# First attention of a four-layer network: the depthwise convolution of the values moves from 128x128 slices between regions to four batches of 32x32 TensorE tiles around the first regions

## The chip, the cores and the metric

The kernel runs on one core of a Trainium2 chip. The metric is the device time of one launch in microseconds (us), the median of several runs. One launch processes eight images, one after the other, and writes the whole output.

## The reference, cut to what matters

Four residual layers work on an image of 56 x 56 pixels and 256 channels, each on a group-normalised copy of its input. The change touches layer 0, a bi-level routing attention with 8 heads of 32 channels and 7 x 7 regions of 8 x 8 tokens. Each of a region's 64 queries attends to the tokens of the 4 most similar regions (256 keys) and takes the softmax over its best 32 keys. To the attention's output a depthwise 3x3 convolution of the values is added (the program's name for it is lepe), then an output projection follows:

```python
score, index = jax.lax.top_k(attn, k2)            # k2 = 256 // 8 = 32
...
out = jnp.einsum('bhnsk,bhnskd->bhnsd', a_g, v_sel)
...
lepe = jax.lax.conv_general_dilated(v, lepe_w, (1, 1), 'SAME', feature_group_count=C) + lepe_b[None, :, None, None]
out = out + lepe
out = jnp.einsum('bchw,oc->bohw', out, out_w) + out_b[None, :, None, None]
```

Layer 1 is a diffusion step with depthwise convolutions and five updates, layer 2 a window attention with a depthwise convolution of its own, layer 3 a 3x3 convolution with signs as weights. They stay as they are.

## The kernel before, in words

**The images.** Every engine has a loop over the eight images with the same stages in it: load and turn, normalise, project, first attention, output projection, layer 1, and so on. All data are 32-bit floats here, and the 256 channels stand as 128 partitions by 2 halves (index a). PSUM is one tensor, `bank`, of 8 banks of 512 columns.

**The first attention** goes region by region, r = 0 to 48, and within a region tile by tile, j = 0 to 3 (a tile is two heads of 64 queries by 256 keys). The work on one tile is a chain over the engines:

- SyncE gathers queries, keys and values of the chosen regions (`sp_gather0`, L452, L454, L458).
- TensorE computes the scores of region r + 2 into bank j (`score`, L601).
- ScalarE copies them to SBUF (`copy`, L1000).
- VectorE finds the best 32 of each row: four rounds of MAX8 (L1405) and MATCH_REPLACE8 (L1409) over the four tiles. It starts a region when all four tiles of its scores have been copied (L1400).
- ScalarE takes three exponentials (`exps`, L1006 to L1008), GpSimd subtracts what is not kept (L1615), TensorE transposes (`turn`, L611), ScalarE evacuates (`evac`, L1012), TensorE multiplies by the values (`values`, L618), VectorE normalises (`norm`, L1426), TensorE turns the result and adds what `att` holds of the convolution (`turn_out`, L629, L630), and ScalarE writes the sum back to `att` (`out_evac`, L1016).

The code of region 0 and of the first and last lap of eight regions is written out; the laps between are a loop. On each engine instructions run in the order in which they are written, so a ScalarE copy of scores waits for everything written ahead of it on ScalarE.

**The convolution before** is done for one row of seven regions (448 pixels) and one channel half at a time: 14 blocks per image, each of 9 matmuls that have a 128x128 diagonal matrix of tap weights (`diag`) stationary and the shifted, padded values (`VP0`) moving, all into bank 7 (`lepe`, L637). A 32-bit matmul shows as two MATMUL records, so a block is 18 records. ScalarE evacuates a block with one activation that adds the bias (`evac_lepe`, L1020). Block (row 0, half 0) stands ahead of the scores of region 0, block (0, 1) ahead of the scores of region 1, block (1, 0) inside region 0, and the later ones are cut in slices of 2 or 3 taps and put after tile 1 of each region (tables `SECOND_HALF`, `FIRST_HALF`). The last block ends in region 43.

**Layer 2 has the other form already.** `depthwise` in `pe_attend2` (L814) computes its convolution with 32x32 blocks of the diagonals: for each tap 16 matmuls, four row groups i by four column groups j, where column group j takes another stripe of the image and row group i writes bank base + i. Its results are evacuated by ScalarE (L976) for two of the row groups and by VectorE (L1336) for the other two, 8 instructions of 32 partitions each per batch and engine.

Of the kernel before, what the change touches and what calls it, by code (L numbers as in the profile page):

```python
# [16 lines left out]
P = 128  # L17
H = W = 56
# [4 lines left out]
TAPS = 9  # L23
# [17 lines left out]
SECOND_HALF = {1: range(0, 3), 2: range(3, 6), 3: range(6, 9)}  # L41
FIRST_HALF = {4: range(0, 2), 5: range(2, 4), 6: range(4, 6), 7: range(6, 8), 8: range(8, 9)}
# [54 lines left out]
def build_blocks(nc, x, w0_qkv, b0_qkv, w0_lepe, b0_lepe, w0_out, b0_out,  # L97
# [4 lines left out]
    with ExitStack() as ctx:  # L102
# [46 lines left out]
        lepe_w = sb("lepe_w", [P, 2, TAPS])  # L149
        dw2_w = sb("dw2_w", [P, 2, TAPS])  # L150
# [210 lines left out]
        lepe_mm = stage("lepe_mm", 2 * R0)  # L361
        lepe_evac = stage("lepe_evac", 2 * R0, 1)
# [233 lines left out]
        def pe_attend0(pe, img):  # L596
# [27 lines left out]
            def turn_out(r):  # L624

                pe.wait_ge(*o_norm.at(img, r + 1))
                pe.wait_ge(*lepe_evac.at(img, 2 * (r // R0) + 2))
                pe.sem_inc(passed, 1)
                pe.matmul(bank[:, 4, 2 * P:3 * P], lhsT=ident, rhs=att[:, :, bass.ds(r * TOK0, TOK0)], start=True, stop=False)  # L629
                pe.matmul(bank[:, 4, 2 * P:3 * P], lhsT=osb[:, :, :].rearrange("p j d -> p (j d)"), rhs=ident, start=False, stop=True).then_inc(o_turned.sem, 1)  # L630

            def lepe(row, a, taps, wait=True):

                if taps[0] == 0:
                    pe.wait_ge(*lepe_evac.at(img, 2 * row + a))
                for t in taps:
                    m = pe.matmul(bank[:, 7, 0:BLK[0]], lhsT=diag[:, t, a, :], rhs=region_view(VP0[:, a, t // 3:t // 3 + H, t % 3:t % 3 + W], 0, row),  # L637
                                  start=t == 0, stop=t == TAPS - 1)
                if taps[-1] == TAPS - 1:
                    m.then_inc(lepe_mm.sem, 1)  # L640

            def region(r, v, nth_next, nth, first=False, second=False, last=False, ahead=None):


                s = v % 2
                if not first:
                    values(r - 1, 1 - s, (v - 1) % VS, TILES - 1)
                if not first and not second:
                    turn_out(r - 2)
                if not last:  # L650
                    pe.wait_ge(*kq_in[s].at(img, 80 * nth_next))
                    for j in range(TILES):
                        score(r + 2, s, j)
                for j in range(TILES):
                    turn(r, j)
                    if j > 0:
                        if j == 1:
                            pe.wait_ge(*v_in[v].at(img, 64 * nth))
                        values(r, s, v, j - 1)
                    if j == 1 and ahead:  # L660
                        lepe(*ahead)

            def lap(i, first=False, last=False):

                for n in range(1, 2 * VS + 1):
                    if n in SECOND_HALF:
                        ahead = (i + 1, 1, SECOND_HALF[n])
                    else:
                        ahead = None if last else (i + 2, 0, FIRST_HALF[n])
                    region(2 * VS * i + n, n % VS, VS * i + n // 2 + 2, 2 * i + n // VS + 1, second=first and n == 1,  # L670
                           last=last and n >= 2 * VS - 1, ahead=ahead)
# [5 lines left out]
            lepe(0, 0, range(TAPS))  # L677
# [3 lines left out]
            lepe(0, 1, range(TAPS))  # L681
# [3 lines left out]
            region(0, 0, 2, 1, first=True, ahead=(1, 0, range(TAPS)))  # L685
# [309 lines left out]
        def act_attend0(act, img):  # L995
# [22 lines left out]
            def evac_lepe(row, a):  # L1018
                act.wait_ge(*lepe_mm.at(img, 2 * row + a + 1))
                act.activation(att[:, a, bass.ds(row * BLK[0], BLK[0])], bank[:, 7, 0:BLK[0]], ACT.Identity, bias=lepe_b[:, a:a + 1]).then_inc(lepe_evac.sem, 1)  # L1020

            def region(r, s, first=False, second=False, last=False, before_last=False):
                if not first:
                    evac(r - 1, TILES - 1)
                    if not before_last:
                        copy(r + 1, 1 - s, TILES - 1)
                if not first and not second:
                    out_evac(r - 2)
                for j in range(TILES):
                    exps(r, s, j)  # L1030
                    if j > 0:
                        evac(r, j - 1)
                        if not last:
                            copy(r + 2, s, j - 1)
# [5 lines left out]
            evac_lepe(0, 0)  # L1040
            for j in range(TILES):
                copy(0, 0, j, again=False)
            evac_lepe(0, 1)
            for j in range(TILES):
                copy(1, 1, j, again=False)
            region(0, 0, first=True)
            evac_lepe(1, 0)

            def lap(i, first=False, last=False):
                for n in range(1, 2 * VS + 1):  # L1050
                    region(2 * VS * i + n, n % 2, second=first and n == 1, last=last and n >= 2 * VS - 1, before_last=last and n == 2 * VS)
                    if n == max(SECOND_HALF):
                        evac_lepe(i + 1, 1)
                    if n == max(FIRST_HALF) and not last:
                        evac_lepe(i + 2, 0)
# [787 lines left out]
        def _(dve):  # L1843
# [10 lines left out]
            dve_bn(dve)  # L1854

# [91 lines left out]
```

## Time and profile before

| | |
|---|---|
| median of 3 runs | 15237.65 us (15236.96 to 15238.36) |
| the profiled execution | 15239.04 us, span in the trace 15237.4 us |
| busy: PE (TensorE matmuls) | 12828.3 us (84%) |
| busy: DVE (VectorE) | 9866.0 us (65%) |
| busy: ACT (ScalarE) | 5182.7 us (34%) |
| busy: POOL (GpSimd) | 4457.0 us (29%) |
| mean granted TensorE clock | 0.833 |

Times in rows are us from the start of the span unless marked ns. PE is TensorE's matmuls, PEld its weight loads, DVE is VectorE, ACT is ScalarE, SPq the DMA queue work of SyncE. Bracketed at a row's end stands how long the engine was idle before it and what released it; "issue" is idle time in which the engine waited for nothing that the profile shows. PEclk is the clock that the chip granted TensorE, 1.00 for 2.4 GHz and 0.50 for 1.2 GHz. The sharing of busy time is a mean over stages with different limits: the first attention of the first image runs from about 209 to 812 us, its output projection follows, then layer 1 up to about 1445 us.

### The profile page before, as it was taken

The page shows a single profiled execution, that of the slowest core. Times are in us where ns is not written, and L with a number is a line of the kernel's source. Part 1 is how long each engine was busy: PE and PEld are TensorE (multiplying, and loading weights), DVE is VectorE, ACT ScalarE, POOL GpSimd, SP SyncE. Part 2 cuts the span into 40 slices and gives each one's busy share as a digit, 9 for nine tenths or more (in the row PEclk, how much of TensorE's full clock was granted, in tenths as well). Part 3 has the DMA queues.
Part 4 walks back from the last instruction along what each step waited for, and adds up shares of the span by engine and source line. Part 5 has one row for each costly group of instructions (what it writes and reads, how often), then busy time and mean ns, then how long its engine had stood idle before and what let it go on. Part 6 is the DMA issues. An engine that isn't in the chain of part 4 may idle for free. (4 is left out here: it accounts for less than half of the span.)

```text
span 15237.4 us, 267690 instructions
## 1 busy us (share of the span) xinstructions
PE 12828.3 (84%) x73504; PEld 8581.6 (56%) x73504; DVE 9866.0 (65%) x27754; ACT 5182.7 (34%) x14275; POOL 4457.0 (29%) x5717
## 2 busy tenths in 40 slices
PE   6789987898779887798877989779897798977989
PEld 3466644766447664476644766447664476644766
DVE  5976359763597536975369753697537975279752
ACT  3622236222362224622146221462214622145221
POOL 1233312333123331233312333124331243312433
PEclk8789787997879978799787997879978799777997
DMA  2100321003210032100321003210132101321013
GB/s 72 50 3 16 97 58 50 1 19 95 59 49 1 22 92 60 48 1 26 90 60 46 0 27 89 62 45 0 32 85 62 43 0 35 82 64 42 0 36 83
DMA packets 1099129, 686.69 MB, mean 45 GB/s; under 512 B 583778, under 2 KB 1041650, under 8 KB 1098354
## 3 DMA queue, kind: packets, MB, share of 16 engines
q1 hardware_dynamic: 1032818, 574.39, 14.1%
q0 software_dynamic: 65536, 103.01, 2.4%
q8 instruction: 358, 5.87, 0.2%
q14 instruction: 417, 3.42, 0.1%
HBM read 496.89 MB, written 179.85 MB: 44 GB/s over the span
## 5 line engine op out<-in xcount | busy, mean ns | idle before, releaser
L1409 DVE MATCH_REPLACE8 scratch<-scratch 128x256 f32<-128x256 f32 x6272 | 2496.5, 411 | 0.0
L1405 DVE MAX8 scratch<-scratch 128x8 f32<-128x256 f32 x6272 | 2186.2, 412 | 171.4 <-ACT scratch L1000 171.0
L1615 POOL TENSOR_TENSOR scratch<-scratch 128x256 f32<-128x256 f32 x1568 | 1138.6, 726 | 3778.1 <-ACT scratch L1008 3778.1
L611 PE MATMUL bank<-mat,scratch 128*128 128x128 f32 x3136 | 862.6, 368 | 1204.2 <-POOL scratch L1615 1063.7
L611 PEld LDWEIGHTS bank<-mat,scratch 128*128 128x128 f32 x3136 | 433.8, 177 | 1833.5 <-issue 1379.3
L637 PE MATMUL bank<-vpad,diag 128*128 (+1 forms) x2016 | 1432.4, 868 | 7.4 <-ACT scratch L935 7.4
L1558 DVE TENSOR_TENSOR scratch<-scratch,bank 128x2240 f32<-128x2240 f32 x448 | 1112.7, 2484 | 273.6 <-ACT scratch L1112 155.9
L500 POOL DMA_DIRECT2D scratch<-v_dram x2048 | 1062.3, 519 | 743.4 <-issue 343.3
L1012 ACT ACTIVATE scratch<-bank 128x256 f32<-128x256 f32 x1568 | 597.9, 381 | 1161.4 <-PE bank L611 1114.9
L835 PEld LDWEIGHTS bank<-scratch 98*128 98x128 f32 x4096 | 884.5, 328 | 166.2 <-issue 166.2
L835 PE MATMUL bank<-scratch 98*128 98x49 f32 x4096 | 924.8, 412 | 29.2 <-issue 18.5
L618 PE MATMUL bank<-scratch 128*64 128x32 f32 x12544 | 817.6, 259 | 88.1 <-ACT scratch L1012 61.5
L1242 DVE TENSOR_SCALAR scratch<-bank,bias 128x392 f32<-128x392 f32 (+1 forms) x360 | 231.4, 652 | 996.9 <-PE bank L572 985.3
L618 PEld LDWEIGHTS bank<-scratch 128*64 128x64 f32 x12544 | 634.8, 171 | 424.9 <-issue 298.1
L880 PE MATMUL bank<-vpad,w3s 128*128 (+1 forms) x4032 | 796.6, 358 | 91.8 <-ACT vpad L990 91.8
L1551 DVE TENSOR_TENSOR scratch<-scratch,xnp 128x1120 f32<-128x1120 f32 x224 | 406.0, 1852 | 699.8 <-ACT scratch L1116 699.8
L637 PEld LDWEIGHTS bank<-vpad,diag 128*128 128x128 f32 x2016 | 557.9, 299 | 497.0 <-issue 474.8
L716 PE MATMUL bank<-xnp,diag 128*128 (+1 forms) x4032 | 794.0, 356 | 40.1 <-ACT xnp L911 40.1
L716 PEld LDWEIGHTS bank<-xnp,diag 128*128 128x128 f32 x4032 | 770.9, 191 | 44.2 <-ACT xnp L911 40.8
L1112 ACT ACTIVATE scratch<-bank 128x448 f32<-128x448 f32 x336 | 182.6, 543 | 1801.3 <-PE bank L759 1801.3
L1007 ACT ACTIVATE scratch<-scratch 128x256 f32<-128x256 f32 x1568 | 784.8, 501 | 0.0
L1008 ACT ACTIVATE scratch<-scratch 128x256 f32<-128x256 f32 x1568 | 782.6, 499 | 0.0
(229 smaller groups left out, 24273.9 us busy)
## 6 DMA issues: line engine op xcount, KB each, us to landing
scratch<-k_dram SPq DMA_DIRECT2D x1568, 64.0 KB, 1.8
scratch<-v_dram SPq DMA_DIRECT2D x1568, 64.0 KB, 2.1
scratch<-v_dram POOLq DMA_DIRECT2D x2048, 49.0 KB, 2.3
scratch<-k_dram SPq DMA_DIRECT2D x1024, 49.0 KB, 2.1
diag_g<-k_dram SPq DMA_DIRECT2D x1024, 49.0 KB, 2.1
scratch<-in_x SPq DMA_DIRECT2D x63, 448.0 KB, 8.2
q_dram<-scratch SPq DMA_DIRECT2D x56, 448.0 KB, 2.5
k_dram<-scratch SPq DMA_DIRECT2D x56, 448.0 KB, 3.2
```

The source lines that it names most:

```text
L500: pool.dma_start(v2g[TOK2 * (t % 2):TOK2 * (t % 2) + TOK2, s, i, t // 2], v2_dram[bass.ds(ids[i * TOPK + t], 1)].rearrange("r t c -> (r t) ...
L611: t = pe.transpose(bank[:, 4, c * P:(c + 1) * P], ee[:, j, c * P:(c + 1) * P], ident)
L618: m = pe.matmul(bank[64 * a:64 * a + 64, 5 + s, j * HD:(j + 1) * HD], lhsT=pt[:, j % 2, c, a * 64:a * 64 + 64], rhs=vg[:, v, c, a * P + 32 ...
L637: m = pe.matmul(bank[:, 7, 0:BLK[0]], lhsT=diag[:, t, a, :], rhs=region_view(VP0[:, a, t // 3:t // 3 + H, t % 3:t % 3 + W], 0, row), start ...
L716: m = pe.matmul(bank[:, 2 + which, q * E1:(q + 1) * E1], lhsT=d[:, t, q, :], rhs=xnp[:, q, bass.ds(c.n * ROWS1 + t // 3, ROWS1), t % 3:t % ...
L835: m = pe.matmul(bank[:, 4 + s, (2 * a + i) * TOK2:(2 * a + i + 1) * TOK2], lhsT=v2g[0:HK2, v, i, c, a * P:(a + 1) * P], rhs=pt2[0:HK2, s, ...
L880: m = pe.matmul(bank[:, b + o, 0:CHUNK], lhsT=w3s[:, t, q, o::2], rhs=parts[k][:, q, bass.ds(8 * g + t // 3, 8), t % 3:t % 3 + W], start=n ...
L1007: act.activation(er[:, j, :], rem[:, s, j, :], ACT.Exp, bias=nmax[:, s, j:j + 1])
L1405: dve.max(best[:, s, j, 8 * k:8 * k + 8], src[:, j]).then_inc(step, 1)
L1409: dve.match_replace(rem[:, s, j], best[:, s, j, 8 * k:8 * k + 8], src[:, j], REMOVED).then_inc(step, 1)
L1558: m = dve.tensor_tensor(prod[p], coef[p], bank[:, p, 0:A1].unsqueeze(1).to_broadcast([P, TERMS, A1]), ALU.mult)
L1615: pool.tensor_tensor(ee[:, j, :], ee[:, j, :], er[:, j, :], ALU.subtract).then_inc(kept.sem, 1)
```

## The change

All 14 blocks of an image are computed in four batches, one per channel half and part of the image. Batch n has half a = n // 2 and part n % 2: part 0 is region rows 0 to 3, part 1 region rows 4 to 6. For each of 9 taps there are 16 (part 0) or 12 (part 1) matmuls of 32x32 tiles with 448 columns; row group i takes channels 32i to 32i + 31 and writes bank 4 + i, column group j takes region row 4 * part + j and writes partitions 32j to 32j + 31. All four batches use the same banks 4 to 7, so batch n waits until batch n - 1 has been evacuated. Batch 0 stands ahead of the scores of region 0, batch 1 ahead of those of region 1, batch 2 behind them, batch 3 inside region 0 behind the scores of region 2, and TensorE then waits for its evacuation, since banks 4 to 6 are also those of the attention. ScalarE evacuates each batch with 16 or 12 activations of 32 partitions by 448 columns: batch 0 ahead of the copies of region 0, batch 1 ahead of those of region 1, batch 2 ahead of region 0's exponentials, batch 3 behind the exponentials of tile 0. The bias is laid out once at the start by 16 small VectorE copies (`lepe_bs`). Nothing of the convolution is left between the regions, and `turn_out` no longer waits for it.

The diff, cut to what is used below:

```diff
@@ pe_attend0
             def turn_out(r):
 
                 pe.wait_ge(*o_norm.at(img, r + 1))
-                pe.wait_ge(*lepe_evac.at(img, 2 * (r // R0) + 2))
-                pe.sem_inc(passed, 1)
...
-            def lepe(row, a, taps, wait=True):
-
-                if taps[0] == 0:
-                    pe.wait_ge(*lepe_evac.at(img, 2 * row + a))
-                for t in taps:
-                    m = pe.matmul(bank[:, 7, 0:BLK[0]], lhsT=diag[:, t, a, :], rhs=region_view(VP0[:, a, t // 3:t // 3 + H, t % 3:t % 3 + W], 0, row),
-                                  start=t == 0, stop=t == TAPS - 1)
...
+            def lepe(n):
+
+                a, part = n // 2, n % 2
+                if n > 0:
+                    pe.wait_ge(*lepe_evac.at(img, n))
+                    pe.sem_inc(passed, 1)
+                for t in range(TAPS):
+                    for i in range(4):
+                        g = slice(32 * i, 32 * i + 32)
+                        for j in range(4 - part):
+                            m = pe.matmul(bank[32 * j:32 * j + 32, 4 + i, 0:BLK[0]], lhsT=diag[g, t, a, g],
+                                          rhs=region_view(VP0[g, a, t // 3:t // 3 + H, t % 3:t % 3 + W], 0, 4 * part + j), start=t == 0, stop=t == TAPS - 1)
+                m.then_inc(lepe_mm.sem, 1)
...
                     for j in range(TILES):
                         score(r + 2, s, j)
+                if first:
+                    lepe(3)
+                    pe.wait_ge(*lepe_evac.at(img, 4))
+                    pe.sem_inc(passed, 1)
                 for j in range(TILES):
                     turn(r, j)
...
-                    if j == 1 and ahead:
-                        lepe(*ahead)
...
-            lepe(0, 0, range(TAPS))
+            lepe(0)
             pe.wait_ge(*kq_in[0].at(img, 80))
             for j in range(TILES):
                 score(0, 0, j)
-            lepe(0, 1, range(TAPS))
+            lepe(1)
             pe.wait_ge(*kq_in[1].at(img, 80))
             for j in range(TILES):
                 score(1, 1, j)
-            region(0, 0, 2, 1, first=True, ahead=(1, 0, range(TAPS)))
+            lepe(2)
+            region(0, 0, 2, 1, first=True)
@@ act_attend0
-            def evac_lepe(row, a):
-                act.wait_ge(*lepe_mm.at(img, 2 * row + a + 1))
-                act.activation(att[:, a, bass.ds(row * BLK[0], BLK[0])], bank[:, 7, 0:BLK[0]], ACT.Identity, bias=lepe_b[:, a:a + 1]).then_inc(lepe_evac.sem, 1)
+            def evac_lepe(n):
+
+                a, part = n // 2, n % 2
+                act.wait_ge(*lepe_mm.at(img, n + 1))
+                for i in range(4):
+                    for j in range(4 - part):
+                        m = act.activation(att[32 * i:32 * i + 32, a, (4 * part + j) * BLK[0]:(4 * part + j + 1) * BLK[0]],
+                                           bank[32 * j:32 * j + 32, 4 + i, 0:BLK[0]], ACT.Identity, bias=lepe_bs[32 * j:32 * j + 32, a, i:i + 1])
+                m.then_inc(lepe_evac.sem, 1)
...
                     exps(r, s, j)
+                    if first and j == 0:
+                        evac_lepe(3)
...
@@ vector, once at the start
             dve_bn(dve)
+            for i in range(4):
+                for j in range(4):
+                    dve.tensor_copy(lepe_bs[32 * j:32 * j + 32, :, i], lepe_b[32 * i:32 * i + 32, :])
```

What stands on TensorE's queue from the end of the projection to region 0's first transposes, before (L637 is the convolution, L601 the scores, L611 the transposes, L618 the values, and one MATMUL here is one of the program's; the other rows are waits and registers):

```order
L675 REGISTER_ALU
L635 REGISTER_ALU
L637 MATMUL bank<-vpad,diag 128x448 x9
L678 ISA
...
L601 MATMUL bank<-scratch 64x256 x2
L635 REGISTER_ALU
L637 MATMUL bank<-vpad,diag 128x448 x9
L682 ISA
...
L601 MATMUL bank<-scratch 64x256 x2
L609 ISA
L611 MATMUL bank<-mat,scratch 128x128 x4
```

Two blocks of 9 matmuls stand ahead of region 0's first transpose. The same stretch with the change (L639 is the convolution, L600 the scores, L610 the transposes; L633 is the wait for the evacuation of the batch ahead, L657 the step behind the wait for the last one):

```order
L674 REGISTER_ALU
L639 MATMUL bank<-vpad,diag 32x448 x144
...
L600 MATMUL bank<-scratch 64x256 x2
L639 MATMUL bank<-vpad,diag 32x448 x108
...
L633 REGISTER_ALU
L639 MATMUL bank<-vpad,diag 32x448 x144
...
L633 REGISTER_ALU
L639 MATMUL bank<-vpad,diag 32x448 x108
L657 REGISTER_ALU
L608 ISA
L610 MATMUL bank<-mat,scratch 128x128 x4
```

Ahead of the first transpose there are now 504 small matmuls in four groups.

What stands on ScalarE's queue at the same place before (L1020 evacuates the convolution, L1000 copies scores, L1006 to L1008 are the exponentials of a tile):

```order
L1020 ACTIVATE att<-bank,small 128x448
L999 ISA
L1000 ACTIVATE scratch<-bank 128x256
...
L1020 ACTIVATE att<-bank,small 128x448
L999 REGISTER_ALU
L1000 ACTIVATE scratch<-bank 128x256
...
L1006 ACT_TABLE_LOAD
L1006 ACTIVATE scratch<-scratch 128x32
L1007 ACTIVATE scratch<-scratch 128x256
L1008 ACTIVATE scratch<-scratch 128x256
```

One activation of the convolution stands ahead of each region's copies. The same stretch with the change (L1024 evacuates the convolution):

```order
L1024 ACTIVATE att<-bank,lepe_bs 32x448
L1024 ACTIVATE att<-bank,lepe_bs 32x448 x15
L999 ISA
L1000 ACTIVATE scratch<-bank 128x256
...
L1024 ACTIVATE att<-bank,lepe_bs 32x448 x11
...
L1024 ACTIVATE att<-bank,lepe_bs 32x448 x15
L1006 ACT_TABLE_LOAD
L1006 ACTIVATE scratch<-scratch 128x32
L1007 ACTIVATE scratch<-scratch 128x256
L1008 ACTIVATE scratch<-scratch 128x256
L1021 REGISTER_ALU
```

Ahead of region 0's copies of scores stand 16 activations where one stood, ahead of region 1's copies 12 more, ahead of the first exponential 16 more, and behind the first tile's exponentials the last 12.

## Rows read from the trace of the kernel before

**Rows 1.** Of the page, part 5 (costliest groups): the steps of a tile and the convolution.

```profile
L1409 DVE MATCH_REPLACE8 scratch<-scratch 128x256 f32<-128x256 f32 x6272 | 2496.5, 411 | 0.0
L1405 DVE MAX8 scratch<-scratch 128x8 f32<-128x256 f32 x6272 | 2186.2, 412 | 171.4 <-ACT scratch L1000 171.0
L1615 POOL TENSOR_TENSOR scratch<-scratch 128x256 f32<-128x256 f32 x1568 | 1138.6, 726 | 3778.1 <-ACT scratch L1008 3778.1
L611 PE MATMUL bank<-mat,scratch 128*128 128x128 f32 x3136 | 862.6, 368 | 1204.2 <-POOL scratch L1615 1063.7
...
L637 PE MATMUL bank<-vpad,diag 128*128 (+1 forms) x2016 | 1432.4, 868 | 7.4 <-ACT scratch L935 7.4
```

**Rows 2.** Busy time in stretches: length, PE, PEld, DVE, ACT, POOL (instructions), PEclk, DMA share, GB/s.

```profile
200.00:250.00 50.00, 40.80 (x163) 19.45 (x161) 24.05 (x99) 15.71 (x42) 4.07 (x6) 0.86 0.29 82
250.00:300.00 50.00, 35.70 (x288) 20.09 (x286) 49.37 (x212) 31.64 (x110) 12.15 (x17) 0.80 0.18 53
...
700.00:750.00 50.00, 36.38 (x278) 20.48 (x278) 50.00 (x217) 30.05 (x103) 11.62 (x16) 0.73 0.17 49
750.00:800.00 50.00, 30.39 (x232) 18.41 (x232) 50.00 (x217) 31.55 (x109) 12.72 (x18) 0.59 0.10 29
```

**Rows 3.** Timeline of VectorE around regions 0 to 2 (start, duration, what).

```profile
222.69 1.49 DVE L1405 MAX8 scratch<-scratch 128x8 f32<-128x256 f32 x4 [15.81 <-ACT scratch L1000]
...
234.37 1.40 DVE L1405 MAX8 scratch<-scratch 128x8 f32<-128x256 f32 x4
...
250.63 1.41 DVE L1405 MAX8 scratch<-scratch 128x8 f32<-128x256 f32 x4 [4.57 <-ACT scratch L1000]
```

**Rows 4.** Timeline of TensorE's matmuls, same stretch.

```profile
209.11 7.33 PE L637 MATMUL bank<-vpad,diag 128*128 128x448 f32 x18 [0.91 <-ACT scratch L935]
220.18 1.45 PE L601 MATMUL bank<-scratch 32*64 32x256 f32 x16 [3.74 <-DMA scratch<-k_dram]
221.56 9.68 PE L637 MATMUL bank<-vpad,diag 128*128 128x448 f32 x18
```

**Rows 5.** Timeline of ScalarE, same stretch.

```profile
221.34 1.21 ACT L1000 ACTIVATE scratch<-bank 128x256 f32<-128x256 f32 x4 [3.85 <-PE bank L601]
231.28 0.63 ACT L1020 ACTIVATE att<-bank,small 128x448 f32<-128x448 f32 x1 [8.73 <-PE bank L637]
231.86 1.21 ACT L1000 ACTIVATE scratch<-bank 128x256 f32<-128x256 f32 x4
233.09 1.28 ACT L1006 ACT_TABLE_LOAD   x1
234.50 0.32 ACT L1006 ACTIVATE scratch<-scratch 128x32 f32<-128x32 f32 x1
...
235.22 0.49 ACT L1008 ACTIVATE scratch<-scratch 128x256 f32<-128x256 f32 x1
...
237.31 0.38 ACT L1012 ACTIVATE scratch<-bank 128x256 f32<-128x256 f32 x1 [0.50 <-PE bank L611]
237.59 0.38 ACT L1000 ACTIVATE scratch<-bank 128x256 f32<-128x256 f32 x1
```

**Rows 6.** Timeline of ScalarE: evacuations of layer 2's batches in the first image.

```profile
1560.19 3.99 ACT L976 ACTIVATE att<-bank 32x392 f32<-32x392 f32 x8 [8.49 <-PE bank L814]
1568.02 3.99 ACT L976 ACTIVATE att<-bank 32x392 f32<-32x392 f32 x8 [3.83 <-PE bank L814]
```

**Rows 7.** Timeline of TensorE: layer 2's batches in the second image.

```profile
3446.51 15.37 PE L814 MATMUL bank<-vpad,diag 32*32 32x392 f32 x575
3467.70 17.63 PE L814 MATMUL bank<-vpad,diag 32*32 32x392 f32 x576 [5.82 <-issue]
```

**Rows 8.** Busy time in two stretches of those batches.

```profile
3451.00:3456.00 5.00, 5.00 (x211) 4.11 (x203) 1.37 (x3) 1.38 (x3) 2.11 (x4) 1.00 0.15 23
3466.00:3471.00 5.00, 3.30 (x81) 1.84 (x94) 0.51 (x1) 0.00 (x0) 3.88 (x9) 0.50 0.96 229
```

**Rows 9.** Timeline of VectorE in the start of the program.

```profile
72.12 0.16 DVE L1459 TENSOR_TENSOR bnc<-bns 128x2 f32<-128x2 f32 x1
```

More of the change, by code:

```diff
@@ L39 @@
 LAPS = (REG0 - 1) // (2 * VS)
-SECOND_HALF = {1: range(0, 3), 2: range(3, 6), 3: range(6, 9)}
-FIRST_HALF = {4: range(0, 2), 5: range(2, 4), 6: range(4, 6), 7: range(6, 8), 8: range(8, 9)}
 REMOVED = -1.0e30
@@ L149, in build_blocks @@
         lepe_w = sb("lepe_w", [P, 2, TAPS])
+        lepe_bs = sb("lepe_bs", [P, 2, 4])
         dw2_w = sb("dw2_w", [P, 2, TAPS])
@@ L360, in build_blocks @@
         o_evac = stage("o_evac", REG0, 2)
-        lepe_mm = stage("lepe_mm", 2 * R0)
-        lepe_evac = stage("lepe_evac", 2 * R0, 1)
+        lepe_mm = stage("lepe_mm", 4)
+        lepe_evac = stage("lepe_evac", 4)
         hid_mm = stage("hid_mm", 1)
@@ L626, in turn_out, with region @@
                 pe.wait_ge(*o_norm.at(img, r + 1))
-                pe.wait_ge(*lepe_evac.at(img, 2 * (r // R0) + 2))
-                pe.sem_inc(passed, 1)
                 pe.matmul(bank[:, 4, 2 * P:3 * P], lhsT=ident, rhs=att[:, :, bass.ds(r * TOK0, TOK0)], start=True, stop=False)
                 pe.matmul(bank[:, 4, 2 * P:3 * P], lhsT=osb[:, :, :].rearrange("p j d -> p (j d)"), rhs=ident, start=False, stop=True).then_inc(o_turned.sem, 1)
-            def lepe(row, a, taps, wait=True):
-                if taps[0] == 0:
-                    pe.wait_ge(*lepe_evac.at(img, 2 * row + a))
-                for t in taps:
-                    m = pe.matmul(bank[:, 7, 0:BLK[0]], lhsT=diag[:, t, a, :], rhs=region_view(VP0[:, a, t // 3:t // 3 + H, t % 3:t % 3 + W], 0, row),
-                                  start=t == 0, stop=t == TAPS - 1)
-                if taps[-1] == TAPS - 1:
-                    m.then_inc(lepe_mm.sem, 1)
-            def region(r, v, nth_next, nth, first=False, second=False, last=False, ahead=None):
+            def lepe(n):
[10 more added lines that the diff above has]
+                m.then_inc(lepe_mm.sem, 1)
+            def region(r, v, nth_next, nth, first=False, second=False, last=False):
                 s = v % 2
@@ L659, in region @@
                         values(r, s, v, j - 1)
-                    if j == 1 and ahead:
-                        lepe(*ahead)
             def lap(i, first=False, last=False):
                 for n in range(1, 2 * VS + 1):
[L666 to L669, printed above, removed]
                     region(2 * VS * i + n, n % VS, VS * i + n // 2 + 2, 2 * i + n // VS + 1, second=first and n == 1,
-                           last=last and n >= 2 * VS - 1, ahead=ahead)
+                           last=last and n >= 2 * VS - 1)
             pe.wait_ge(*diag_made[0].at(img, 1))
@@ L1039, in act_attend0 @@
             act.wait_ge(*v_out[0].at(img, 16 * R0))
-            evac_lepe(0, 0)
+            evac_lepe(0)
             for j in range(TILES):
                 copy(0, 0, j, again=False)
-            evac_lepe(0, 1)
+            evac_lepe(1)
             for j in range(TILES):
                 copy(1, 1, j, again=False)
+            evac_lepe(2)
             region(0, 0, first=True)
-            evac_lepe(1, 0)
             def lap(i, first=False, last=False):
@@ L1051, in lap @@
                     region(2 * VS * i + n, n % 2, second=first and n == 1, last=last and n >= 2 * VS - 1, before_last=last and n == 2 * VS)
[L1052 to L1055, printed above, removed]
             lap(0, first=True)
```

## The prediction

> **What bounds the kernel now.** The page's costliest groups come first. VectorE's top-k of the first attention takes 2496.5 + 2186.2 us in 2 x 6272 instructions, and before MAX8 VectorE was idle for 171.4 us in all, 21.4 us an image, waiting for ScalarE's copies of scores (L1000). The convolution's matmuls take 1432.4 us of TensorE, 179 us an image [rows 1]. These two numbers need not meet, so I read stretches of the first image next. From 250 us on VectorE is busy for 49.37 to 50.00 of every 50 us, while TensorE has 11 to 14 us of every 50 free [rows 2]. VectorE sets the pace of the regions, and the convolution's slices run beside it. The last of these stretches, 750 to 800 us, lies behind the last block of the convolution: TensorE is busy for 30.39 us there instead of 36.38, its clock is down to 0.59, and VectorE still completes the same 217 instructions in 50.00 us.
>
> The timeline of VectorE then shows where it waits in an image: 15.81 us ahead of region 0 and 4.57 us ahead of region 2 [rows 3]. Together 20.4 of the 21.4 us, so almost nothing is lost inside the loop. The timelines of TensorE and ScalarE explain them. Block (0, 0) takes 7.33 us from 209.11, and is followed by a wait of 3.74 us for the gathered keys, so it delays nothing [rows 4]. ScalarE copies region 0's scores from 221.34 on, and VectorE starts at 222.69 [rows 3, 5]. The second wait is the block inside region 0, 18 records as in the rows shown, which keeps the transposes behind it and so ScalarE's copies of region 2.
>
> **What the change removes.** 126 matmuls (252 records) per image and 14 activations. Those between the regions lie wholly under VectorE; their removal is worth at most the part of the waits that is not the two above, 21.4 - 20.4 = 1.0 us an image. I take 0. The clock will be lower between regions when TensorE does less; at 0.59 without slices VectorE stayed full [rows 2], so this is also costed at 0. If that cover were gone, the price would be paid 48 times per image.
>
> **What it adds, all of it ahead of region 2.** The four batches share banks 4 to 7, so they form one chain: batch, evacuation, next batch, next evacuation. I work its parts out for the first image, from TensorE's start at 209.1.
>
> *A batch on TensorE.* Layer 2 has the same form with 392 columns. Two full batches without a wait (575 records) took 15.37 us, 7.7 us each [rows 7]; the two evacuations of the first image start 7.83 us apart [rows 6]. With 448 columns a batch takes between 7.7 us (if the starting of instructions sets its pace) and 7.7 x 448 / 392 = 8.8 us (if the columns do). I take 8.8 for 16 tiles. With 12 tiles it is between 7.7 x 12 / 16 = 5.8 and 8.8, and I take the middle, 7.3. Three of the four batches come after TensorE has stood idle for an evacuation. After such an idle time the clock is at 0.50, and from 3467.70 to 3471 matmuls start 41 ns apart (81 in 3.3 us), against 23.7 ns (211 in 5 us) at full clock [rows 7, 8]; the pair of batches behind it took 17.63 us, 2.3 more [rows 7]. The same is seen in the blocks now, 9.68 us against 7.33 [rows 4]. Batches: 8.8 + (7.3 + 2.3) + (8.8 + 2.3) + (7.3 + 2.3) = 39.1 us; bounds 27.0 (7.7 and 5.8, no slow clock) and 42.1 (all as 16 tiles, slow clock thrice).
>
> TensorE: Matmul & The Clock Gate in the Trainium skill (section "Wait — 56ns, not 53.3ns?") says that matmul starts never come closer than about 25 ns however few columns they have. The trace nearly agrees, with 211 starts in 5 us, 23.7 ns apart [rows 8]. If that rule set the pace here, batches would take 7.2 and 5.4 us, together an estimated 32.1 us with the three slow starts, and the time would come out at about 15523.
>
> *An evacuation on ScalarE.* Nobody shares it now: 16 or 12 activations of 32 partitions by 448 columns with a bias. One of 128 partitions by 448 columns with a bias takes 0.63 us, and I take the same for 32 [rows 5]; those of layer 2, of 32 partitions with 392 columns and no bias take 3.99 us for 8, 0.50 each, and do not overlap [rows 6]. So 56 x 0.63 = 35.3 us (10.1 or 7.6 a batch); bounds 0.57 (0.50 x 448 / 392, or 231.86 - 231.28 if the next one overlaps [rows 5]) and 0.64, so 31.9 to 35.8. The old first two activations, 0.63 each, go [rows 5], but are inside the old start times. TensorEngine Tiling (Array Packing) in the Trainium skill (section "PSUM Bottleneck") warns that tiling does not speed up evacuation and advises sharing it between ScalarE and VectorE. The rows agree: 35.3 us of evacuation stand against 39.1 of matmuls.
>
> *Handovers.* Seven, some 0.3 us each: 2.1 us (the one from ScalarE's copies to VectorE takes 222.69 - 222.55 = 0.14 [rows 3, 5]).
>
> **When VectorE starts its regions.** Evacuation 0 ends at 209.1 + 8.8 + 0.3 + 10.1 = 228.3. The copies stand behind it on ScalarE (1.21 us [rows 5], and 0.14), so region 0 starts at 229.7, 7.0 us later than now. It lasts 234.37 - 222.69 = 11.7 us [rows 3], to 241.4. Batch 1 starts when evacuation 0 has ended; with its evacuation and region 1's copies that gives 228.3 + 0.3 + 9.6 + 0.3 + 7.6 + 1.4 = 247.5. VectorE waits 6.1 us, and finishes region 1 at 259.2. The chain of all four ends at 209.1 + 39.1 + 35.3 + 2.1 = 285.6; the exponentials of tile 0 and their table load (1.28 + 1.2 us [rows 5]) hide beside batch 3. From there to the last copy of region 2: three more tiles of exponentials at 1.2 us, four pairs of evacuation and copy at 0.66 us [rows 5], for the last tile GpSimd's 0.73 us and the transposes' 0.4 [rows 1], together 7.3 us, and 0.1 to VectorE. Region 2 starts at 293.0 instead of 250.6 [rows 3]: **42.4 us per image**, made of 7.0 + 6.1 + 33.8 us of new waits less the old 4.6 (rounding aside). Behind it ScalarE has 20 of every 50 us free [rows 2] and feeds region 3 in time, so nothing is won back and nothing more is lost.
>
> *Once:* 16 small copies on VectorE ahead of the preparation of layer 3's weights; the nearest row is 0.16 us [rows 9], so at most 2.6 us, at least 0; I take 2.
>
> **Sum.** 8 x 42.4 + 2 = 341 us on the profiled execution's 15239.0 gives 15580; that execution lies 1.4 us above the median shown, so 15579, 2.2% slower. With the low bounds (27.0 + 31.9 + 1.0 + 7.4 from 209.1) region 2 starts at 276.4: 25.8 us an image, 206 in all, 15444. With the high bounds (42.1 + 35.8, handovers 2.9, and one stall of 5.82 us as between layer 2's batches [rows 7]) it starts at 303: 52.5 us an image, 420 in all, 15660.
>
> **The rivals.** A change below 0.2% (30 us) cannot be told from none in this kernel.
>
> 1. *Serial start as summed*, batches by columns: about 15579. Chance 0.56.
> 2. *Serial start, batches paced by instruction starts*: 7.7 and 5.8 us, together 33.9 with the slow starts, 5.2 us less an image: 15537. For it: 23.7 to 26.7 ns a start [rows 7, 8]. Against it: a tile's 18 passes in 7.7 us are 0.43 us each, near the 0.41 us that a pass of 448 columns takes in a whole array (7.33 / 18 [rows 4]), so columns may set it just as well. Chance 0.24.
> 3. *Stalls of TensorE inside every batch.* In layer 2 TensorE stood 5.82 us behind 575 records, waiting for nothing that the profile shows [rows 7], while the DMA share was 0.96 [rows 8]. Here the share is 0.29 over 200 to 250 us [rows 2]. Such a stall in each of four batches adds 4 x 5.8 us over the sum without: 42.4 + 23.3 = 65.7 an image, 15765. Chance 0.10.
> 4. *Faster: VectorE's own instructions speed up* once TensorE no longer streams 128 partitions out of SBUF beside them. Place: MAX8 and MATCH_REPLACE8, 585 us an image. Its gain outweighs the late start from 42.4 / 585 = 7.2% on; at 10% the time would be 15579 - 8 x 58.5 = 15111. Against it: VectorE completes 217 instructions in 50 us with the slices and without [rows 2]. Chance 0.02.
> 5. *The start is hidden*: the batches fit beside the gathers and region 0 and 1, and the old 4.57 us goes; between 15200 and 15268. Against it: the first copy stands behind 10 us of evacuations on one engine. Chance 0.02. The last 0.06 are for starts shorter than all bounds.
>
> **Numbers.** Predicted 15579, range 15455 to 15690: it holds rivals 1 and 2 with most of their bounds and leaves out stalls in every batch and the cases below. Faster 0.02, same 0.02, slower 0.96.
>
> **What would show it.** In the profile after: VectorE's wait for L1000 rises from 171 to about 510 us in all, in three places an image (some 23, 6 and 34 us); the gaps lie before region 2 above all; four evacuations of 10 and 7.6 us in a row on ScalarE with TensorE idle during each; VectorE full from region 2 on, TensorE's clock lower there. It is wrong if the wait ahead of region 2 is under 20 us, if the stretches of the loop show more than 217 instructions in 50 us, or if a gap opens inside the loop.

## The result, and the profile after

The changed kernel took 15539.3 us (median of 4 runs, 15535.8 to 15554.0) against 15238.0 us before, a ratio of 1.0199 with a 95% interval of 1.0181 to 1.0217: 301 us slower, 38 per image. The profiled execution has a span of 15534.1 us.

The page's groups after, in the form of [rows 1]:

```profile
L1409 DVE MAX8 scratch<-scratch 128x8 f32<-128x256 f32 x6272 | 2212.5, 429 | 490.4 <-ACT scratch L1000 490.4
L1413 DVE MATCH_REPLACE8 scratch<-scratch 128x256 f32<-128x256 f32 x6272 | 2523.7, 428 | 0.0
```

VectorE's idle time ahead of MAX8, all of it for ScalarE's copies of scores, rose from 171.4 to 490.4 us: 319 us, more than the whole loss. The convolution's group, taken from the list of all groups:

```profile
L639 PE MATMUL bank<-vpad,diag 32*32 32x448 f32 x8064 | 311.3, 630 | 195.7 <-ACT att L1024 189.5 <-ACT scratch L935 6.2
L1024 ACT ACTIVATE att<-bank,lepe_bs 32x448 f32<-32x448 f32 x448 | 280.4, 626 | 285.2 <-PE bank L639 280.0
```

TensorE is busy with it for 311.3 us where it was 1432.4, so the tiles do what they promise: the convolution takes 1121 us less of TensorE's time, and the kernel is slower. (TensorE's busy time as a whole falls by 395 us only, from 12828.3 to 12433.0: its mean granted clock fell from 0.833 to 0.768, and other matmuls take longer, those of L630, now L627, a median of 421 ns in the first image instead of 275.) The two idle columns show why the kernel is slower: TensorE stood 189.5 us behind ScalarE's evacuations (L1024), and ScalarE 280.0 us behind the batches. They take turns.

VectorE's timeline around the first three regions of the first image, as in [rows 3]:

```profile
233.61 1.41 DVE L1409 MAX8 scratch<-scratch 128x8 f32<-128x256 f32 x4 [23.24 <-ACT scratch L1000]
...
251.09 1.41 DVE L1409 MAX8 scratch<-scratch 128x8 f32<-128x256 f32 x4 [5.79 <-ACT scratch L1000]
...
294.74 1.41 DVE L1409 MAX8 scratch<-scratch 128x8 f32<-128x256 f32 x4 [31.95 <-ACT scratch L1000]
```

And the chain that it waits for, on TensorE's timeline and then on ScalarE's:

```profile
212.47 9.14 PE L639 MATMUL bank<-vpad,diag 32*32 32x448 f32 x288 [0.78 <-ACT scratch L935]
...
232.38 9.65 PE L639 MATMUL bank<-vpad,diag 32*32 32x448 f32 x216 [6.96 <-ACT att L1024]
...
249.85 10.62 PE L639 MATMUL bank<-vpad,diag 32*32 32x448 f32 x288 [7.21 <-ACT att L1024]
...
270.86 9.17 PE L639 MATMUL bank<-vpad,diag 32*32 32x448 f32 x216 [9.77 <-ACT att L1024]
```

```profile
222.03 10.21 ACT L1024 ACTIVATE att<-bank,lepe_bs 32x448 f32<-32x448 f32 x16 [9.70 <-PE bank L639]
...
242.06 7.64 ACT L1024 ACTIVATE att<-bank,lepe_bs 32x448 f32<-32x448 f32 x12 [8.60 <-PE bank L639]
...
260.51 10.21 ACT L1024 ACTIVATE att<-bank,lepe_bs 32x448 f32<-32x448 f32 x16 [9.56 <-PE bank L639]
...
280.06 7.64 ACT L1024 ACTIVATE att<-bank,lepe_bs 32x448 f32<-32x448 f32 x12 [6.82 <-PE bank L639]
```

Read the two fences in turns: 212.47, 222.03, 232.38, 242.06, and so on to 280.06 + 7.64. Each engine's bracket is about the other's row. From 212.47 the chain takes 75.2 us: 38.6 of batches, 35.7 of evacuations, and handovers.

Inside the loop, stretches as in [rows 2]:

```profile
300.00:350.00 50.00, 30.67 (x252) 18.95 (x252) 50.00 (x216) 30.38 (x104) 12.37 (x17) 0.50 0.19 53
...
750.00:800.00 50.00, 30.34 (x251) 18.79 (x252) 50.00 (x215) 31.37 (x108) 13.10 (x18) 0.50 0.17 48
```

VectorE has 215 to 216 instructions in 50 us where [rows 2] have 217, and is busy all the time; TensorE's clock has gone down to 0.50 and nobody waits for it. From the start of region 2 to the last MAX8 of an image it is 555.2 us, where it was 556.5 (means of eight images).

**Where the 301 us lie.** For each image one row of the MAX8 line gives the count, the shortest, median and longest duration in ns, and the first and the last start in us. Before, in the first two images, and after:

```profile
L1405 DVE MAX8 scratch<-scratch x784: 387/409/432, 222.7 to 807.0; 128x8 f32<-128x256 f32 x196
...
L1405 DVE MAX8 scratch<-scratch x784: 385/409/428, 2116.4 to 2701.4; 128x8 f32<-128x256 f32 x196
```

```profile
L1409 DVE MAX8 scratch<-scratch x784: 395/441/480, 233.6 to 849.9; 128x8 f32<-128x256 f32 x196
...
L1409 DVE MAX8 scratch<-scratch x784: 394/432/455, 2164.8 to 2781.8; 128x8 f32<-128x256 f32 x196
```

From first to last MAX8 it is 584.3 and 585.0 us before, 616.3 and 617.0 after. Over all eight images the means are 584.6 and 616.6, 32.1 more per image. From the last MAX8 of an image to the first of the next it is 1308.8 us before and 1313.8 after (mean of seven), while the wait ahead of region 0, which lies in it, grew by 23.24 - 15.81 = 7.4; so 2.4 us an image were won in the other stages. Sum: 8 x (32.1 + 7.4) = 316, plus 3.4 us at the program's start (the first batch begins at 212.47 instead of 209.11 [rows 4]), less 7 x 2.4 = 17: 302 us, up to the last MAX8 of the eighth image (14363.3 instead of 14061.1). Behind it the changed kernel takes 5.5 us less, so the two profiled executions differ by 297 us; the medians differ by 301.

### The profile page after: what moved, and what is told of

Same layout as the page of the kernel before. It is cut to its first block and busy times, and to the rows that moved or that the text cites. A ratio compares the mean times of both kernels' runs of the same rounds, so it can differ in the third digit from the quotient of the medians.

```text
span 15534.1 us, 278737 instructions
## 1 busy us (share of the span) xinstructions
PE 12433.0 (80%) x79552; PEld 8517.8 (55%) x79552; DVE 9864.8 (64%) x27770; ACT 5427.5 (35%) x14611; POOL 4465.2 (29%) x5717
## 5 line engine op out<-in xcount | busy, mean ns | idle before, releaser
L1409 DVE MAX8 scratch<-scratch 128x8 f32<-128x256 f32 x6272 | 2212.5, 429 | 490.4 <-ACT scratch L1000 490.4
L610 PE MATMUL bank<-mat,scratch 128*128 128x128 f32 x3136 | 1072.0, 445 | 1813.8 <-POOL scratch L1619 1554.9
L610 PEld LDWEIGHTS bank<-mat,scratch 128*128 128x128 f32 x3136 | 452.7, 203 | 2382.3 <-issue 1416.3
L617 PEld LDWEIGHTS bank<-scratch 128*64 128x64 f32 x12544 | 808.3, 216 | 429.5 <-issue 388.4
L617 PE MATMUL bank<-scratch 128*64 128x32 f32 x12544 | 979.0, 299 | 27.7 <-ACT scratch L1012 27.7
L716 PEld LDWEIGHTS bank<-xnp,diag 128*128 128x128 f32 x4032 | 778.8, 193 | 46.1 <-ACT xnp L911 40.8
L1008 ACT ACTIVATE scratch<-scratch 128x256 f32<-128x256 f32 x1568 | 781.4, 498 | 0.0
L716 PE MATMUL bank<-xnp,diag_g 128*128 (+1 forms) x4032 | 781.3, 352 | 0.0
L716 PEld LDWEIGHTS bank<-xnp,diag_g 128*128 128x128 f32 x4032 | 761.7, 189 | 1.3
```

Of the source, the lines that this page charges most:

```text
L610: t = pe.transpose(bank[:, 4, c * P:(c + 1) * P], ee[:, j, c * P:(c + 1) * P], ident)
L617: m = pe.matmul(bank[64 * a:64 * a + 64, 5 + s, j * HD:(j + 1) * HD], lhsT=pt[:, j % 2, c, a * 64:a * 64 + 64], rhs=vg[:, v, c, a * P + 32 ...
L716: m = pe.matmul(bank[:, 2 + which, q * E1:(q + 1) * E1], lhsT=d[:, t, q, :], rhs=xnp[:, q, bass.ds(c.n * ROWS1 + t // 3, ROWS1), t % 3:t % ...
L1008: act.activation(ee[:, j, :], sc_sb[:, s, j, :], ACT.Exp, bias=nmax[:, s, j:j + 1]).then_inc(exped.sem, 1)
L1409: dve.max(best[:, s, j, 8 * k:8 * k + 8], src[:, j]).then_inc(step, 1)
```

## The experiments

All ratios are to the kernel before on the same chip. The five variants of the changed kernel test the chain: shorten one of its two links each, reorder what is beside it, and share a link.

**t_one_tap.**

```diff
-                for t in range(TAPS):
+                for t in range(1):
...
```

> The changed kernel with 1 of the 9 taps in each batch, so 8 of 9 matmuls of the convolution are left out (56 instead of 504 per image); all evacuations, waits and the order stay. Serial chain to region 2: the four batches shrink from 38.6 to some 6 us, the evacuations stay, VectorE's region 2 starts some 30 us earlier in each image: about 15298 us, still some 60 us (7 per image) slower than the kernel before, since 35 us of evacuations and the waits between remain. Rival, that something else than the chain (code loading, a lower clock between regions) holds the time: no less than 15500.

Measured: 15336.1 us, ratio 1.0062 (1.0045 to 1.0078). VectorE starts region 2 at 265.86 - 211.88 = 54.0 us after the first batch, 28.3 earlier than in the changed kernel, and first to last MAX8 takes 593.1 us in each image. The chain theory holds, the rival doesn't; the time is 38 us above the number expected. 14 us of that are region 2's start (30 an image expected, 28.3 found). The batches shrank by 32 us, from 38.6 to 6.4, but the first evacuation did not follow the first batch, which ended at 212.93:

```profile
216.41 10.21 ACT L1024 ACTIVATE att<-bank,lepe_bs 32x448 f32<-32x448 f32 x16 [4.67 <-DMA v_dram<-scratch]
```

It waited some 3 us more for the DMA that writes the values, a wait that the first batch had covered. The rest of the 38 us is in the other stages. From the last MAX8 of an image to the first of the next it is 1312.0 us in the mean (1308.1 to 1315.5), only 1.7 less than in the changed kernel, although the wait ahead of region 0, which lies in it, is 5 us shorter; why is open.

**t_wide_evac.**

```diff
-                for i in range(4):
-                    for j in range(4 - part):
-                        m = act.activation(att[32 * i:32 * i + 32, a, (4 * part + j) * BLK[0]:(4 * part + j + 1) * BLK[0]],
+                for i in range(4 - part):
+                    m = act.activation(att[:, a, (4 * part + i) * BLK[0]:(4 * part + i + 1) * BLK[0]],
```

> The changed kernel with 4 or 3 evacuations of 128 partitions per batch in place of 16 or 12 of 32, so 14 activations per image as before instead of 56; the pieces go to the wrong places of att, the matmuls stay as they are. Serial chain: 42 activations fewer of 0.64 us, some 27.5 us less per image, about 15320 us. Rival, that evacuations cost nothing because TensorE's batches set the pace alone: above 15500.

Measured: 15318.5 us, ratio 1.0049 (1.0033 to 1.0066), as expected. Four or three wide activations in place of 16 or 12 narrow ones win 221 us, 27.6 per image: more than two thirds of the loss. In the first image the evacuations themselves take 7.8 us instead of 35.7, and the last two batches 2.9 us less; part of this goes where TensorE now waits for the gathered keys ahead of batch 1. Region 1 no longer waits, and TensorE's timeline shows the batches nearly in a row:

```profile
212.04 9.14 PE L639 MATMUL bank<-vpad,diag 32*32 32x448 f32 x288 [0.78 <-ACT scratch L935]
...
225.79 9.61 PE L639 MATMUL bank<-vpad,diag 32*32 32x448 f32 x216
...
237.27 9.15 PE L639 MATMUL bank<-vpad,diag 32*32 32x448 f32 x288 [1.25 <-ACT att L1023]
...
248.81 7.73 PE L639 MATMUL bank<-vpad,diag 32*32 32x448 f32 x216 [1.77 <-ACT att L1023]
```

The last two run at a granted clock of 1.00 throughout and take 9.15 and 7.73 us, where they took 10.62 and 9.17 in the changed kernel, whose clock was at 0.50 in their first 2 us. So the slow clock costs about 1.5 us in each of these two, and 12 tiles take 0.84 of the time of 16. Batch 1 starts at 0.50 in both kernels and takes 9.61 and 9.65 us, 1.9 more than the 7.73. What TensorE had waited for here, 3.23 us ahead of region 0's scores, was the gathered keys.

**t_half_cols.**

```diff
-                            m = pe.matmul(bank[32 * j:32 * j + 32, 4 + i, 0:BLK[0]], lhsT=diag[g, t, a, g],
...
+                            m = pe.matmul(bank[32 * j:32 * j + 32, 4 + i, 0:BLK[0] // 2], lhsT=diag[g, t, a, g],
+                                          rhs=half_view(VP0[g, a, t // 3:t // 3 + H, t % 3:t % 3 + W], 4 * part + j), start=t == 0, stop=t == TAPS - 1)
```

`half_view` gives four of the eight image rows of a region.

> The changed kernel with 224 instead of 448 columns in each matmul of the batches (the other half of the convolution is left out); number of instructions, evacuations and order stay. If columns set a batch's pace, the four batches shrink from 38.6 to about 22 us: 16 to 17 us less per image, about 15407 us. If the starting of instructions does (23.7 ns a start), they shrink only to about 31 us: 8 less per image, about 15477 us.

Measured: 15489.3 us, ratio 1.0161 (1.0144 to 1.0178). From the first batch to region 2 it is 73.2 us, 9.1 less, near the second number. But the two hypotheses were posed too simply. The rows of the matmuls at full clock, first start to last start, show it: the first batch of the changed kernel (448 columns), two batches of layer 2 in the kernel before (392), and the first 157 records of this run (224):

```profile
L639 PE MATMUL bank<-vpad,diag x288: 532/556/620, 212.5 to 221.1; 32*32 32x448 f32 x144
```

```profile
L814 PE MATMUL bank<-vpad,diag x576: 484/493/530, 3446.5 to 3461.4; 32*32 32x392 f32 x192
```

```profile
L642 PE MATMUL bank<-vpad,diag x157: 345/370/402, 213.0 to 215.8; 32*32 32x224 f32 x157
```

With 448 columns starts are 8.6 us / 287 = 30.0 ns apart, with 392 it is 14.9 / 575 = 25.9, with 224 it is 2.8 / 156 = 18. (The prediction had 23.7 for 392 columns and the expectation uses it; why that is too small stands below.) From 392 to 448 columns the distance grows by 1.16 and the columns by 1.14, so columns set it there; from 448 to 224 it falls by two fifths only, so at 224 something else takes part. Batches of whole regions are on the side of the columns.

That the time came out near the second number has one more cause. TensorE stood still inside the first and the third batch, waiting for nothing that the profile shows ("issue"); the rows of the first:

```profile
212.99 3.19 PE L642 MATMUL bank<-vpad,diag 32*32 32x224 f32 x157 [0.78 <-ACT scratch L938]
217.00 2.66 PE L642 MATMUL bank<-vpad,diag 32*32 32x224 f32 x128 [0.81 <-issue]
221.00 0.56 PE L642 MATMUL bank<-vpad,diag 32*32 32x224 f32 x3 [1.35 <-issue]
```

The first batch so took 8.57 us, hardly less than the 9.14 with 448 columns; the four took 8.57 + 6.75 + 8.45 + 5.68 = 29.5 us, with 2.8 us of such gaps in them. The same three gaps stand in every image; their origin is open.

**t_copies_first.** ScalarE copies the scores of regions 0 and 1 ahead of evacuations 0 and 1, and TensorE computes the scores of region 1 ahead of batch 1:

```diff
@@ pe_attend0
-            lepe(1)
             pe.wait_ge(*kq_in[1].at(img, 80))
             for j in range(TILES):
                 score(1, 1, j)
+            lepe(1)
             lepe(2)
@@ act_attend0
-            evac_lepe(0)
             for j in range(TILES):
                 copy(0, 0, j, again=False)
-            evac_lepe(1)
+            evac_lepe(0)
             for j in range(TILES):
                 copy(1, 1, j, again=False)
+            evac_lepe(1)
             evac_lepe(2)
```

> The changed kernel with ScalarE's copies of scores of regions 0 and 1 ahead of the first two evacuations, and the scores of region 1 ahead of batch 1. Chain theory: VectorE starts regions 0 and 1 some 7 and 6 us earlier, but region 2 waits for the same chain, so nothing is won, and the chain itself starts its first evacuation some 4 us later: 0 to 4 us more per image, 15540 to 15570 us. Rival, that the waits ahead of regions 0 and 1 count by themselves: 13 us less per image, about 15435 us.

Measured: 15581.0 us, ratio 1.0221 (1.0204 to 1.0238). VectorE's timeline:

```profile
227.09 1.41 DVE L1409 MAX8 scratch<-scratch 128x8 f32<-128x256 f32 x4 [16.15 <-ACT scratch L1000]
...
299.47 1.41 DVE L1409 MAX8 scratch<-scratch 128x8 f32<-128x256 f32 x4 [49.09 <-ACT scratch L1000]
```

Counted from the first batch, region 0 starts 7 us earlier and region 1 without a wait, and all of it comes back ahead of region 2: 49.09 us there, the first evacuation being 4.2 us later. This is the clearest of the runs: the waits ahead of regions 0 and 1 are no loss of their own; they are slack in front of the one wait that ends last. The time lies 11 us above the expected range.

**t_split_evac.** VectorE evacuates row groups 2 and 3, ScalarE 0 and 1, with a semaphore of its own:

```diff
-                for i in range(4):
+                for i in range(2):
...
+            evac_lepe(0)
             region(0, 0, first=True)
+            evac_lepe(1)
             region(1, 1, second=True)
+            evac_lepe(2)
+            evac_lepe(3)
```

> The changed kernel with row groups 2 and 3 of each batch evacuated by VectorE, groups 0 and 1 by ScalarE, as layer 2 does. Chain theory: the evacuations halve (35.7 to some 18 us), VectorE's work on batches 1 and 2 has to wait for its regions 0 and 1, so region 2 starts some 13 us earlier per image: 15420 to 15450 us, still slower than before by 180 or more. Rival, that VectorE is the bound and every instruction put on it is paid: 28 more of 0.6 us, 17 us more per image, about 15675 us.

Measured: 15472.0 us, ratio 1.0152 (1.0137 to 1.0168): 67 us faster than the changed kernel, where 90 to 120 were expected. Two prices were set too low, that of VectorE's part and that of the slow clock:

```profile
222.88 5.56 DVE L1444 TENSOR_SCALAR att<-bank,lepe_bs 32x448 f32<-32x448 f32 x8 [11.36 <-PE bank L641]
...
229.69 1.41 DVE L1412 MAX8 scratch<-scratch 128x8 f32<-128x256 f32 x4 [1.24 <-ACT scratch L1003]
...
273.65 4.15 DVE L1444 TENSOR_SCALAR att<-bank,lepe_bs 32x448 f32<-32x448 f32 x6 [10.62 <-PE bank L641]
...
284.66 1.41 DVE L1412 MAX8 scratch<-scratch 128x8 f32<-128x256 f32 x4 [6.86 <-ACT scratch L1003]
```

VectorE takes 5.56 us for 8, 0.70 each, and evacuates batch 1 only when region 0 is done. So batch 2 starts at 245.66, and it takes 11.77 us and batch 3 10.48, 2.6 and 2.7 more than at full clock: the granted clock stays at 0.50 to 0.54 for some 6 us in each. Region 2 starts 284.66 - 213.62 = 71.0 us after the first batch, 11.2 earlier than in the changed kernel, which makes 90 us in all; the rest of the difference lies in the other stages, as in t_one_tap. It is no verdict against sharing: the next run gains another 34 us by a different order.

**t_ahead_split.** In addition region 0's exponentials and region 2's scores and copies go ahead of batches 2 and 3:

```diff
...
+                if first:
+                    for j in range(TILES):
+                        exps(r, s, j)
+                        copy(r + 2, s, j)
+                    evac_lepe(2)
+                    evac_lepe(3)
...
```

> As the run with split evacuations, and in addition region 0's exponentials and region 2's scores and copies stand ahead of batches 2 and 3. Chain theory: region 2 can start when VectorE has evacuated batch 3, region 3 starts some 20 us earlier than in the changed kernel: about 15375 us, 15350 to 15400, still slower than before by over 100. If the tiled form could be hidden at all at this place, it would come to 15240 or less.

Measured: 15438.0 us, ratio 1.0128 (1.0113 to 1.0144), 63 us above the number expected and 38 above the upper end of its range, but on the side of the chain theory. First to last MAX8 takes 604.8 us in the mean, still 20 more than before. This is the best of the tiled forms tried that compute the whole convolution. Not tried were tiled batches between the regions, and batches that do not share their banks with the one ahead.

**b_one_tap.** The kernel before with one tap per block:

```diff
                 for t in taps:
+                    if t > 0:
+                        continue
...
```

> The kernel before with 1 of the 9 taps of every block (14 of 126 matmuls per image stay, the rest of the convolution is left out). If the blocks between regions are free and only the block inside region 0 is paid (4.6 us of wait ahead of region 2): 15195 to 15201 us. Rival, that the slices between regions cost VectorE time: well below, 15150 or less.

Measured: 15193.5 us, ratio 0.9966 (0.9953 to 0.9979), 51 us less. First to last MAX8 takes 578.5 us in every image, 6.1 less: the 4.6 of region 2's wait and 1.3 us behind the start of region 2 (555.2 us to the last MAX8 instead of 556.5), most of it the small waits in the loop. The mean granted clock is 0.767 here, as low as with the tiles, and VectorE loses nothing by it. So leaving out 8 of 9 matmuls of the convolution wins 0.34%: a faster convolution could have brought little more.

**b_spread.** The kernel before, with the block that stood whole inside region 0 cut in three slices:

```diff
+FIRST_LAP = {0: (1, 0, range(0, 3)), 1: (1, 0, range(3, 6)), 2: (1, 0, range(6, 9)),
+             3: (1, 1, range(0, 3)), 4: (1, 1, range(3, 6)), 5: (1, 1, range(6, 9)),
+             6: (2, 0, range(0, 3)), 7: (2, 0, range(3, 6)), 8: (2, 0, range(6, 9))}
...
-            region(0, 0, 2, 1, first=True, ahead=(1, 0, range(TAPS)))
+            region(0, 0, 2, 1, first=True, ahead=FIRST_LAP[0])
...
```

The evacuations of blocks (1, 0) and (1, 1) move with them, behind regions 2 and 5 on ScalarE.

> The kernel before with block (1, 0) cut in three slices of 3 taps behind tile 1 of regions 0, 1 and 2, block (1, 1) in regions 3 to 5, block (2, 0) in regions 6 to 8; the whole convolution is computed, in whole arrays. If the wait of 4.6 us ahead of region 2 comes from the whole block inside region 0: it goes, 15201 us (15198 to 15206). If the wait is of another origin or comes back in a later region: 15235 to 15240.

Measured: 15208.3 us, ratio 0.9975 (0.9965 to 0.9985). The MAX8 line of the first two images:

```profile
L1411 DVE MAX8 scratch<-scratch x784: 396/420/452, 223.4 to 803.4; 128x8 f32<-128x256 f32 x196
...
L1411 DVE MAX8 scratch<-scratch x784: 386/409/432, 2114.0 to 2694.3; 128x8 f32<-128x256 f32 x196
```

580.0 and 580.3 us instead of 584.3 and 585.0. It beats both kernels with the whole convolution computed. VectorE has no wait ahead of region 2 any more, so the wait of 4.57 us [rows 3] is shown to come from the whole block inside region 0. The way it took is seen in the kernel before: the block ran on TensorE from 239.01 to 248.49, and ScalarE stood 8.05 us until 248.75 for the transposes of tile 2 behind it.

## Why the prediction was right, and where it was off

**The bound.** VectorE sets the pace and the slices ran beside it for nothing: shown by b_one_tap, where their absence wins only the wait ahead of region 2 and 1.3 us an image in the loop, and by the stretches after.

**The serial start.** Region 2 starts 82.3 us after the first batch instead of 41.5, 40.8 more; 42.4 was the sum. By its terms, for the first image:

| term | summed | measured |
|---|---|---|
| batches | 8.8 + 9.6 + 11.1 + 9.6 = 39.1 | 9.14 + 9.65 + 10.62 + 9.17 = 38.6 |
| evacuations | 35.3 | 10.21 + 7.64 + 10.21 + 7.64 = 35.7 |
| chain's end to region 2 | 7.4 | 7.0 |
| wait ahead of region 0, in addition | 7.0 | 7.4 |
| wait ahead of region 1 | 6.1 | 5.8 |
| wait ahead of region 2 | 33.8 | 32.0 |
| once, at the start | 2 | 3.4 |

The batches' terms came out by errors against each other, which is luck. 16 and 12 tiles take 9.15 and 7.73 us at full clock, more than the 8.8 and 7.3 assumed, and the three slow starts cost 1.9, 1.5 and 1.4 us, less than 2.3. The handovers, seven at 0.3, measured 0.9 us in all: that is most of the difference in the chain.

**What was set to 0.** The removed slices give back some 1 us an image after all (first to last MAX8 is 32.1 us longer, where the waits ahead of regions 1 and 2 alone make 33.2), 8 us in all: the 1.0 us that the prediction named and took as 0. The other stages took 2.4 us less per image, 17 us, and 5.5 less behind the last MAX8. No step of the prediction had that. It is near what these stages do anyway: from the last MAX8 of an image to the first of the next it was 1306.4 to 1310.1 us before. So of the 40 us between sum and measurement some 13 are the serial start (8 x 1.6), 8 the loop and 22 the other stages, less 1.4 at the program's start. What moves the other stages is open; the output projection of the first image, for one, whose first to last matmul took 23.7 us before, 22.6 after.

**The rivals.** The measured 15539 lies on the number of the rival with batches paced by instruction starts (15537), but not for its reason: that rival had batches of 33.9 us, the chip 38.6. Its number was met because the handovers, the loop and the other stages were each a little cheaper than in the sum. That the measured time lies on it is luck. The likeliest case was right in its mechanism, and 40 us too high. Stalls inside the batches did not show in the changed kernel: no batch of any image has an "issue" gap; with 224 columns they did. A faster top-k did not happen.

**The distance of matmul starts.** The prediction read 211 instructions in 5 us [rows 8] as 211 starts, 23.7 ns apart. A stretch also counts what began ahead of it and still runs in it. 196 matmuls start in those 5 us, 25.5 ns apart, and over the whole two batches it is 25.9. The pace of rival 2, 23.7 to 26.7 ns, was thus read too low at its lower end; the sums, which go by the 7.7 us of a batch, do not change. The Trainium skill, TensorE: Matmul & The Clock Gate, section "Wait — 56ns, not 53.3ns?", gives about 25 ns as the least distance of two starts. With 392 and 448 columns the trace lies above it, at 25.9 and 30.0; with 224 columns it is 18, and here the measurement decides.

**The evacuations.** The Trainium skill, TensorEngine Tiling (Array Packing), section "PSUM Bottleneck", warns that tiles speed up TensorE and not the evacuation. t_wide_evac bears it out: wide evacuations win back 221 us of the 301.

## What to carry to other kernels

TensorE's busy time is worth nothing where another engine sets the pace; ask first whether the work moved was hidden, and then where it lands. A tiling that multiplies the evacuations and reuses its banks turns two engines into one chain, and at the start of this pipeline nothing covered it. When waits stand in a row in front of the bound engine, only the one that ends last is worth an edit: cutting the one block that stood whole in region 0 won 36 us with the whole convolution computed, of the 51 that leaving out 8 of its 9 matmuls wins.

## What the runs showed of the hardware that was not expected

- An activation of 448 columns takes 0.63 us for 32 partitions as for 128 (L1024, L1020), and those of 128 partitions overlap while those of 32 don't: four of 128 took 2.21 us in t_wide_evac, 0.55 each, sixteen of 32 took 10.21, 0.64 each.
- Matmul records of 32x32 tiles start 18 ns apart with 224 columns, 25.9 with 392 and 30.0 with 448 at full clock, and 12 tiles are not a quarter cheaper than 16: 7.73 against 9.15 us. With 12 tiles the starts are 33.5 ns apart, so one tile starts a new pass every 12 x 33.5 = 402 ns, near the 407 of a pass in the whole array (7.33 us / 18 [rows 4]); with 16 tiles it is 16 x 30.0 = 480 ns.
- The mean duration in the records of MATCH_REPLACE8 grew from 411 to 428 ns and that of MAX8 from 412 to 429, while the regions from 2 on took no longer (555.2 us instead of 556.5). Mean durations of back-to-back instructions are not a pace; the time from a first start to a last one is. A count in a short stretch is not quite one either, since it takes in what began ahead of it.
